# Two pairs at the end of the last feed-forward step, other gate banks, and the border's leftovers inside the first slots

**Trace summary.** How to read it: one execution, slowest core, us unless ns; L and a number is a source line. 1 busy time by engine, 2 the same in 40 slices (tenths; PEclk the granted TensorE clock), 3 DMA queues, 4 the chain that set the end, 5 groups by cost and what they waited for, 6 DMA issues and landing times.

```text
span 1603.5 us, 52599 instructions
## 1 busy us (share of the span) xinstructions
PE 1555.3 (97%) x17093; PEld 1081.0 (67%) x17093; DVE 1403.9 (88%) x3248; ACT 1207.7 (75%) x3814; POOL 939.2 (59%) x1017
## 2 busy tenths in 40 slices
PE   8999999799999999999999989999999999999997
PEld 5676676477777777777656556777777777775664
DVE  5899999899999999999777769999999999987996
ACT  6888888499999999999822239999999999993221
POOL 3798988565555555555532225555555555564654
PEclk9999999999999999999999999999999999999999
DMA  4222211211111111111233311111111111123443
GB/s 128 72 64 65 65 56 54 56 46 44 39 46 39 46 41 40 46 39 46 55 85 96 92 44 43 39 48 37 46 42 40 46 39 46 37 66 83 119 120 84
DMA packets 201096, 93.77 MB, mean 58 GB/s; under 512 B 82578, under 2 KB 192060, under 8 KB 201020
## 3 DMA queue, kind: packets, MB, share of 16 engines
q1 hardware_dynamic: 200476, 92.54, 21.9%
q10 hardware_dynamic: 544, 0.26, 0.1%
HBM read 50.74 MB, written 25.23 MB: 47 GB/s over the span
## 4 chain that ended last, share of the span: by engine, by line
PE 88%; POOL 3%; issue 3%; DVE 3%; ACT 1%; DMA 0%; SPq 0%; POOLq 0%; DVEq 0%; ACTq 0%
PE banks L1079 15%; PE banks L1091 7%; PE banks L1184 7%; PE banks L1150 7%; PE banks L1173 6%; PE banks L1416 5%; PE banks L1431 5%; PE banks L1421 5%; PE banks L1206 4%; PE banks L1199 4%; PE banks L1141 3%; PE banks L1133 3%; PE banks L1122 3%; PE banks L648 2%; PE banks L606 2%
## 5 line engine op out<-in xcount | busy, mean ns | idle before, releaser
L857 POOL TENSOR_TENSOR pr<-pr,rl 128x512 f32<-128x512 f32 x256 | 310.4, 1213 | 275.0 <-DVE rl L985 274.9
L938 ACT ACTIVATE pr<-banks,nb 128x128 f32<-128x128 f32 x1024 | 363.1, 379 | 2.6 <-DVE nb L1001 2.6
L839 POOL TENSOR_TENSOR qrot<-qrot,rr 128x512 f32<-128x512 f32 x128 | 133.3, 1042 | 156.2 <-ACT rr L955 156.2
L938 ACT ACTIVATION_READ_ACCUMULATOR pr<-banks,nb 128x1 f32 x1024 | 224.1, 219 | 0.0
L1332 ACT ACTIVATE f_g<-banks,b_s 128x512 f32<-128x512 f32 (+1 forms) x96 | 65.8, 686 | 200.9 <-PE banks L1416 190.7
L1184 PEld LDWEIGHTS banks<-wo_s,oT 128*128 128x128 f32 x1024 | 134.7, 193 | 59.0 <-issue 57.4
L1001 DVE TENSOR_REDUCE nb<-banks 128x8 f32<-128x1024 f32 x128 | 156.7, 1224 | 7.0 <-PE banks L1133 6.7
L993 DVE TENSOR_REDUCE ss<-sq 128x16 f32<-128x1024 f32 x128 | 155.2, 1212 | 2.1 <-ACT sq L888 1.6
L773 DVE TENSOR_TENSOR m1q<-banks,ltab 128x512 f32<-128x512 f32 x128 | 88.5, 692 | 73.8 <-PE banks L1150 73.8
L1079 PE MATMUL banks<-ident,pr 128*128 128x128 f32 x1024 | 140.6, 280 | 4.6 <-POOL pr L857 4.6
L1184 PE MATMUL banks<-wo_s,oT 128*128 128x128 f32 x1024 | 136.0, 276 | 1.4 <-ACT oT L909 1.4
(11 more groups left out here) (128 smaller groups left out, 4134.0 us busy)
## 6 DMA issues: line engine op xcount, KB each, us to landing
ve<-vt SPq DMA_DIRECT2D x128, 128.0 KB, 2.2
hs<-y_d SPq DMA_DIRECT2D x128, 64.0 KB, 1.9
yt<-y_d SPq DMA_DIRECT2D x64, 128.0 KB, 2.1
y_d<-yn SPq DMA_DIRECT2D x64, 128.0 KB, 2.0
f_h<-y_d SPq DMA_DIRECT2D x128, 64.0 KB, 1.9
f_y<-y_d SPq DMA_DIRECT2D x64, 128.0 KB, 2.2
xa<-in_L_attn_x SPq DMA_DIRECT2D x32, 128.0 KB, 2.1
xr<-in_L_attn_x SPq DMA_DIRECT2D x32, 128.0 KB, 2.3
```

The lines of the kernel that those rows point to most:

```text
L857: nc.gpsimd.tensor_tensor(pr[:, e], pr[:, e], rl[:, e].unsqueeze(2).broadcast_to([P, UH, P]), ALU.mult).then_inc(T[("ne", "no")[e]], 1)
L938: a = nc.scalar.activation(pr[:, e, j, :], bank[e][:, j * P:(j + 1) * P], ACT.Exp, bias=nb[:, X.t, UH * e + j:UH * e + j + 1], accum_out=l ...
```

**Old kernel.**

| | before |
|---|---|
| time, median of 3 runs | 1604.76 us (1602.85 to 1604.8) |
| the profiled execution's own time | 1605.31 us |
| its span | 1603.5 us |
| mean granted TensorE clock | 0.994 of full speed |
| TensorE matmul busy | 1555.3 us, 97% |
| VectorE busy | 1403.9 us, 88% |
| ScalarE busy | 1207.7 us, 75% |
| GpSimd busy | 939.2 us, 59% |
| share of TensorE in the chain that ended last | 88% |

**Reference program.**

```python
# 1: random-feature attention, 16 heads of 8, 64 features
x = x + layernorm(attention_by_random_features(layernorm(x)) @ w_out + b_out)
# 2: two layers of local attention (8 heads of 64, window 64) and a gated feed-forward part
y = layernorm(x)
for l in range(2):
    q, k, v = split(shift_token(y) @ wqkv[l])              # l2-normed, scaled, rotated
    y = y + softmax(q k^T over own window and the one before) v @ wo[l]
    h = norm(shift_token(y)) * ln_g[l] + ln_b[l]
    a, g = split(h @ w1[l] + b1[l])                        # 341 columns each
    y = y + (a * gelu(g)) @ w2[l] + b2[l]
# 3
x = x + layernorm(y)
```

**Patch.** Four things are changed. In the last step of the last layer the down projection, the bias add, the layer norm, the residual add and the store are done for two halves of 256 tokens, one after the other, in two banks, and the residual add moves from GpSimd to VectorE. The gate chunks use banks 2, 3, 3 in place of 2, 3, 2, with the wait for a free bank changed to match. What is left of the first stage at the border goes inside the slots: on VectorE after `add_q`, on GpSimd after `norm_k`; only the first block and the eviction that frees a bank stay ahead of slots 0 and 1. And ScalarE copies the second tile's transpose in slot 0 in place of slot 1.

```diff
@@ -406,6 +406,8 @@
             "st2", "mv2", "ve2", "rs2", "ln", "o", "out0", "out1")}
 
 
+
+        E = {k: sem("E_" + k) for k in ("w", "yn", "st", "mv", "ve", "rs", "ln", "o")}
 
         def until(eng, s, v):
 
@@ -685,7 +687,7 @@
                 nc.vector.tensor_copy(a_kvT[:], bank[5][:, 0:N]).then_inc(A["kvT"], 1)
             if on.now:
                 bias_half(1)
-            if on.tail and part in (None, 1):
+            if on.tail and part in (None, "y"):
                 dve.wait_ge(A["w_ps"], k + 1)
                 if on.last:
                     until(dve, A["yn"], l)
@@ -735,6 +737,8 @@
                 until(dve, A["yn"], k)
             if on.last and part in (None, 2):
                 dve.wait_ge(A["st3"], 2 * (l + 1))
+            if part == "y":
+                return
             apart(dve)
             if on.tail and part in (None, 1):
                 merged(a_st2, a_mv2, A["mv2"])
@@ -828,7 +832,11 @@
             if held(i - 2):
                 store(i - 2, p)
 
-        def t_pool(pool, l, i, p, s):
+        def in_slot(l, i, s, k):
+
+            return l == 0 and isinstance(i, int) and 2 * i + s == k
+
+        def t_pool(pool, l, i, p, s, inside=lambda k: None):
 
             def norm_q(X):
                 if not X.live:
@@ -859,6 +867,9 @@
 
             norm_q(Tile(l, i, p, s, 1))
             norm_k(Tile(l, i, p, s, 1))
+            for k in (1, 2, 3, 5, 6):
+                if in_slot(l, i, s, k):
+                    inside(k)
             share(Tile(l, i, p, s, 2), 0)
             share(Tile(l, i, p, s, 2), 1)
 
@@ -964,7 +975,10 @@
 
             weighed(Tile(l, i, p, s, 4))
             values(Tile(l, i, p, s, 2))
-            turned_h(Tile(l, i, p, s, 0))
+            if not in_slot(l, i, s, 1):
+                turned_h(Tile(l, i, p, s, 0))
+            if in_slot(l, i, s, 0):
+                turned_h(Tile(l, i, p, s, -1))
             logarithm(Tile(l, i, p, s, 1))
             root(Tile(l, i, p, s, 1))
             turned_even(Tile(l, i, p, s, 3))
@@ -975,7 +989,7 @@
             turned_k(Tile(l, i, p, s, 1))
             squares_k(Tile(l, i, p, s, 0))
 
-        def t_dve(dve, l, i, p, s):
+        def t_dve(dve, l, i, p, s, inside=lambda k: None):
 
             def inverse(X, e):
                 if not X.live:
@@ -1064,6 +1078,9 @@
             rotate_q(Tile(l, i, p, s, 0))
             residual(Tile(l, i, p, s, 4))
             add_q(Tile(l, i, p, s, 0))
+            for k in (1, 2, 4):
+                if in_slot(l, i, s, k):
+                    inside(k)
             swapped_k(Tile(l, i, p, s, 0))
             inverse(Tile(l, i, p, s, 2), 0)
             straight_k(Tile(l, i, p, s, 0))
@@ -1241,6 +1258,7 @@
 
         M = B // 2
         A_BANK = (4, 5, 1)
+        G_BANK = (2, 3, 3)
         FIRST, REST = range(2), range(2, HC)
 
         def f_sync(sp, l, i, odd=False):
@@ -1284,9 +1302,24 @@
 
             return 64 * (M // 2 * l) + 64 * half_count(i)
 
+        def last_step(l, i):
+            return l == L - 1 and isinstance(i, int) and i == M - 1
+
+        def halves(l, i):
+
+            p = par_of(i, False)
+            return [(h, p, slice(TPB * h, TPB * h + TPB), bank[6 + (p ^ h)][:, TPB * h * P:(TPB * h + TPB) * P])
+                    for h in range(2)]
+
         def f_store(sp, l, i, odd=False):
             p = par_of(i, odd)
             m = l * M + i
+            if last_step(l, i):
+                for h, p, tt, _ in halves(l, i):
+                    sp.wait_ge(E["o"], h + 1)
+                    sp.dma_start(out[bass.ds(2 * i + h, 1)].rearrange("b (t p) d -> p (b t) d", p=P), f_o[:, p, tt, :]
+                                 ).then_inc(G[f"out{p}"], 16)
+                return
             src, ready = (f_o, "o") if l == L - 1 else (f_yn, "yn")
             until(sp, G[ready], i + 1 if l == L - 1 else m + 1)
             for k in range(2):
@@ -1315,7 +1348,11 @@
                                     ALU.add).then_inc(G["yb"], 1)
 
         def f_pool_end(pool, l, i, odd=False):
-            if l == L - 1:
+            if last_step(l, i):
+                until(pool, G["ln"], i)
+                for h, p, tt, _ in halves(l, i):
+                    inv_std(pool, f_ve2[:, tt], f_rs2[:, tt], f_mv2[:, tt, 1], E["mv"], h + 1, E["ve"], E["rs"])
+            elif l == L - 1:
                 p = par_of(i, odd)
                 inv_std(pool, f_ve2[:], f_rs2[:], f_mv2[:, :, 1], G["mv2"], i + 1, G["ve2"], G["rs2"])
                 pool.wait_ge(G["ln"], i + 1)
@@ -1329,7 +1366,7 @@
                 w = HW[c]
                 act.wait_ge(G["g_ps"], HC * m + c + 1)
                 until(act, G["u"], HC * (m - 1) + c + 1)
-                nc.scalar.activation(f_g[0:w, c, :], bank[2 + c % 2][0:w, :], ACT.Gelu,
+                nc.scalar.activation(f_g[0:w, c, :], bank[G_BANK[c]][0:w, :], ACT.Gelu,
                                      bias=b1_s[0:w, l, 1, c:c + 1]).then_inc(G["g"], 1)
 
         def f_dve_stats(dve, l, i, odd=False):
@@ -1374,6 +1411,18 @@
             p = par_of(i, odd)
             m = l * M + i
             dve.wait_ge(G["yb"], m + 1)
+            if last_step(l, i):
+                until(dve, G[f"out{p}"], 32 * (M // 2 * l) + 32 * (half_count(i) - 1))
+                dve.wait_ge(G["rs2"], i)
+                dve.wait_ge(G["ln"], i)
+                for h, p, tt, b in halves(l, i):
+                    dve.wait_ge(E["w"], h + 1)
+                    nc.vector.tensor_tensor(f_yn[:, p, tt].rearrange("p t d -> p (t d)"),
+                                            f_yb[:, p, tt].rearrange("p t d -> p (t d)"), b, ALU.add
+                                            ).then_inc(E["yn"], 1)
+                    dve.wait_ge(E["yn"], h + 1)
+                    stats(dve, f_yn[:, p, tt], f_st2[:, tt], f_mv2[:, tt], TPB, E["st"], TPB * (h + 1), E["mv"])
+                return
             dve.wait_ge(G["w_ps"], m + 1)
             if l < L - 1:
                 until(dve, G[f"out{p}"], 32 * (half_count(i) - 1) + 32 * (M // 2 * l))
@@ -1388,7 +1437,17 @@
 
         def f_dve_last(dve, l, i, odd=False):
 
-            if l == L - 1:
+            if last_step(l, i):
+                dve.wait_ge(G[f"x1_in{par_of(i, odd)}"], 32 * half_count(i))
+                until(dve, G["o"], i)
+                for h, p, tt, _ in halves(l, i):
+                    dve.wait_ge(E["rs"], h + 1)
+                    for t in range(TPB):
+                        j = normal(f_ln[:, tt], f_yn[:, p, tt], f_mv2[:, tt], f_rs2[:, tt], t)
+                    j.then_inc(E["ln"], 1)
+                    dve.wait_ge(E["ln"], h + 1)
+                    nc.vector.tensor_tensor(f_o[:, p, tt], f_ln[:, tt], f_x1[:, p, tt], ALU.add).then_inc(E["o"], 1)
+            elif l == L - 1:
                 p = par_of(i, odd)
                 dve.wait_ge(G["rs2"], i + 1)
                 until(dve, G["o"], i)
@@ -1412,8 +1471,8 @@
                 w = HW[c]
                 k = HC * m + c
 
-                until(pe, G["g"], k - 1 if c else k)
-                nc.tensor.matmul(bank[2 + c % 2][0:w, :], w1_s[:, l, HID + c * P:HID + c * P + w], f_hT[:, p, :],
+                until(pe, G["g"], k - HC + 1 + c)
+                nc.tensor.matmul(bank[G_BANK[c]][0:w, :], w1_s[:, l, HID + c * P:HID + c * P + w], f_hT[:, p, :],
                                  start=True, stop=True).then_inc(G["g_ps"], 1)
                 until(pe, G["u"], k - HC + 1)
                 if isinstance(i, int) and i == 0 and c == 1:
@@ -1426,6 +1485,17 @@
             m = l * M + i
             pe.wait_ge(G["u"], HC * (m + 1))
             until(pe, G["yn"], m - 1)
+            if last_step(l, i):
+                for h, p, tt, b in halves(l, i):
+                    if h:
+                        pe.wait_ge(G["yn"], m)
+                    for t in range(TPB):
+                        for c in range(HC):
+                            k = TPB * h + t
+                            j = nc.tensor.matmul(b[:, t * P:(t + 1) * P], f_u[0:HW[c], p, c, k * P:(k + 1) * P],
+                                                 w2_s[0:HW[c], l, c, :], start=(c == 0), stop=(c == HC - 1))
+                    j.then_inc(E["w"], 1)
+                return
             for t in range(FT):
                 for c in range(HC):
                     j = nc.tensor.matmul(bank[6 + p][:, t * P:(t + 1) * P], f_u[0:HW[c], p, c, t * P:(t + 1) * P],
@@ -1526,9 +1596,9 @@
                         (lambda i, **k: f_pool_end(pool, l, i, **k), -1))
 
             def slot(l):
-                return lambda i, p, s: t_pool(pool, l, i, p, s)
-
-            def a_end(k):
+                return lambda i, p, s: t_pool(pool, l, i, p, s, inside=a_inside)
+
+            def a_inside(k):
                 if k in (1, 2, 3):
                     a_pool(pool, B + 1, A1, odd=True, part=k)
                 if k in (2, 5, 6):
@@ -1548,7 +1618,7 @@
             steps(pool, lambda *a, **k: a_pool(pool, *a, **k), lambda i: first_steps_pool(pool, i))
```

(8 more changed lines are left out.)

**Outcome.** Change in run time: -0.65%.

| | before | after |
|---|---|---|
| time, median | 1604.66 us (6 runs, 1602.85 to 1604.8) | 1593.82 us (6 runs, 1592.41 to 1594.27) |
| ratio | 1 | 0.9935, 95% interval 0.9922 to 0.9947 |
| the profiled execution's own time | 1605.31 us | 1592.41 us |
| its span | 1603.5 us | 1590.6 us |
| mean granted clock | 0.994 | 0.998 |

A forecast was written before the change was run, and what follows sets the result against it. TensorE was taken to bound the first layer's feed-forward steps, a nearly full VectorE the last layer's, VectorE's idle time the border's gain. Gains of 6.5 (steps), 2.4 (end) and 1.5 us (border) sum to 10.4, giving 1594.4 us, between 1590 and 1600.

The forecast's parts named there:

- The first layer's steps: First layer's feed-forward: TensorE sets the pace, so all 0.26 us a step comes back, 3.9 us over fifteen steps.
- The banks' new order: Feed-forward gate banks 2, 3, 3: chunk 0 waits for a gelu some 6 us old, chunk 2 for one about 4.
- The last layer's steps: Last layer's feed-forward: VectorE nearly full, only the 0.17 us wait ahead of f_hT comes back each step, 2.6 us over fifteen.
- The last step in halves: End of kernel: second half's chain starts at the same time on two tiles; gain 2.4 us, one store's issue included.
- The border: Border slots: rotation ahead of leftovers lets norm, transposes and scores begin earlier; gain 1.5 us, bounded by VectorE's idle time.
- The way to the other side: GpSimd's leftovers and VectorE's late k rotation cost 8 us at the border, only 3.9 gained: 1608.9 us; slower by over 0.2%, 0.04.

**Why the prediction was right, and where it was off.**

The kernel became 10.84 us faster, 1604.66 to 1593.82 us; 1594.4 was forecast, a gain of 10.4 us. The main cause is one wait in the feed-forward steps. Chunk 0 of a step wrote the gate bank that chunk 2 of the step before had just used, so TensorE waited for that chunk's gelu on ScalarE. The forecast named this wait, and it was right. With banks 2, 3, 3 in place of 2, 3, 2 the weight load ahead of chunk 0 sits idle 0.28 us, not 0.86, and 14 steps take 114.63 us in each layer where they took 117.8. With the banks changed alone the kernel took 1597.43 us against 1603.29, 5.86 us less. With the whole change but the old wait put back (on a bank that no longer needed it), the steps took 117.8 us again and the time was 1599.63 us, 4.75 less than the kernel before it (1604.38) in place of 10.84.

- **The first layer's steps, forecast 3.9 us, as fifteen steps of 0.26.** The mechanism was right, the size too large: 3.2 us. The 0.26 us were read from one step, by the distance of its matmuls, but the trace's marks gain 0.19 and 0.25 us in turn, 0.23 in the mean over 14 steps. And fourteen passages from one step to the next gain, not fifteen: at the first one TensorE waits 0.77 us for VectorE's f_hT, before and after alike. Two or more steps, or the whole stretch, would have given the size.
- **The banks' new order, forecast to leave chunks 0 and 2 waiting only for gelus some 6 and about 4 us old.** In the trace of after these end about 6.4 and 3.0 us ahead of the chunk. The youngest is one that the forecast did not name: chunk 1 takes the bank that chunk 2's gelu left 1.7 us before, and no wait for ScalarE shows there.
- **The last layer's steps, forecast 2.6 us, on the ground that VectorE is nearly full and has only 0.17 us to give back.** This step failed. It gave 3.2 us, as the first layer did, and its step is 8.27 us, as long as there. With VectorE's last norm halved, its busy time went from 7.81 to 7.39 us of the step and the step stayed at 8.27 us: TensorE sets the pace. The 0.17 us wait ahead of f_hT is not all the slack that VectorE had; it was busy for 7.91 of 8.45 us in a step of the kernel before. The two errors, 0.7 us too much in the first layer and 0.6 us too little in the last, cancelled, and that is luck.
- **The last step in halves, forecast 2.4 us.** The mechanism was right, the size too small: 2.9 us by the trace, with the whole change and with the halves alone (which took 1601.17 us against 1603.29). Counted from the f_yn of step 14, the last step's first f_yn starts 0.81 us earlier (5.06 in place of 5.87 us), since it no longer waits for the whole down projection but follows VectorE's norm of step 14; the chain from there to the last f_o takes 4.98 us in place of 6.15; and what is left after the last f_o fell from 3.18 to 2.28 us. The forecast named one store's issue for this last part, without a size of its own. It also had the second half's chain start at the same time as the old one: it starts 0.46 us later (6.33 us after the f_yn of step 14, not 5.87), as VectorE does the first half ahead of it, and then takes 3.71 us in place of 6.15.
- **The border, forecast 1.5 us, bounded by VectorE's idle time.** The size was too large for the order itself. From slot 0 to slot 5 the new order took 39.94 or 39.95 us in four traces; four kernels with the old order took 40.44, 40.93, 41.67 and 41.77. In the two long ones the granted clock stood at half at the start of slot 3, which then took 8.4 to 8.6 us; in the two short ones it was full there, and slot 3 took 7.56 us, as in the new order. So the order is worth 0.5 to 1.0 us, and 0.9 to 1.0 us more go with where the clock fell. The bound was loose for the same reason: VectorE was idle for 4.14 us over these slots before and for 1.04 after, but for only 1.81 and 2.23 in the old order's two short traces. By the times the new order alone gave 1.13 us, with an interval (0.9984 to 1.0002) that does not part it from nothing.
- **The way to the other side**, GpSimd's leftovers holding up the softmax and costing 8 us at the border, did not come: the slots became shorter, not longer.

By the traces the steps and the end gave 6.4 + 2.9 = 9.3 us, and the border's order 0.5 to 1.0: 9.8 to 10.3 us. The times of the parts alone add up to 5.86 + 1.13 + 2.12 = 9.1 us, and the whole gave 10.84, with an interval of 8.5 to 12.5 us. That the forecast of 10.4 us came so near is in part luck, since each of its four terms was off by about 0.5 us or more, two of them too large and two too small. The two profiled executions differ by 12.9 us. Of these 1.26 us lie at the seam between the layers, where no line was changed: there the granted clock was 0.78 before and 1.00 after. Another 0.29 us lie on the way to the last feed-forward part, where four traces with a fall of the clock at its start took 491.54 to 491.73 us and four without one 491.41 to 491.45. With the 0.9 to 1.0 us of slot 3 these go with the clock. Whether the new order at the border has a hand in the seam's fall is open; four traces with the old order show it there, four with the new one do not, and the times do not decide it.

**What to carry to other kernels.**

Where chunks of a step rotate through banks, ask how old the last reader of a bank is when the next step begins, not only within the step: three chunks over two banks put the youngest reader next to the first writer, and with the repeat moved, 1.7 us or more lie between a bank's last gelu and its next chunk (1505.80 to 1507.48 in the trace), and no wait is left. Take the size of such a wait from many steps, since neighbouring ones differ (0.19 and 0.25 us in turn here). Two traces of nearly equal kernels should be compared stretch by stretch with the granted clock beside it, or a fall of the clock is booked as the change's gain.

**What was not expected of the hardware.**

TensorE's granted clock falls to half, 1.2 GHz, for some microseconds where the pipeline fills or changes stage, and not in the same place in kernels whose program is the same there. At the seam of the layers it cost 1.23 us, TensorE's busy time for the same 49 instructions being 5.45 us at a clock of 0.78 and 4.22 at 1.00. At the start of the first feed-forward part one trace lost 3.4 us in a spell of 10 us at half the clock; two others had a shorter one there, and five none. At the border the old order's slot 3 took 8.4 to 8.6 us where the fall came at its start, and 7.56 where it came earlier. In the border's new order, where VectorE is busy for 38.9 of 39.95 us, the slots took 39.94 us at a clock of 0.91 and 39.95 at 0.96: the deeper fall cost nothing there, where VectorE set the pace.
